# A transformer layer in float32: an order of its own for the last steps, and four pieces of work moved

## The diff under test

- A new function `finish` gives the order of everything behind the last score, in place of the two last unrolled iterations. Iteration `B - 1` leaves its Gelu of half 0 and the rounding behind it (`GE`, `HI`, `LO` of sequence `B - 2`) to it.
- The evacuation `OE` of the last group's PV tile goes from ScalarE to VectorE in every sequence, and stands behind the transposition `MT` in the list.
- Reciprocal and its write (`RCP`, `REC`) of the second half stand ahead of `QKH` and the first W2 tile.
- `FILL` of group 1 (the reads of q and k into SBUF) goes from slot 5 to slot 7.
- The second addition of W2's tile 2 (`W2E`) stands behind `MT`.
- `mm3` takes its products in another order, and the first W1 tile waits for the low part of its input only ahead of the third product.
- The low parts of the Gelu (`LO` 0 and 1) are computed on VectorE instead of GpSimd for the last two sequences.

```diff
--- before.py
+++ after.py
@@ -46,9 +46,40 @@
 SCALED = {"XU": "XUA", "XD": "XDA"}
 
 
+def finish():
+
+    y, z = B - 2, B - 1
+
+    def all_of(kind, b, *ns):
+        return [(kind, b, n) for n in ns]
+
+    def second(b, n):
+        return [("W2B", b, n), ("W2E", b, n)]
+
+    return (
+        all_of("GE", y, 0) + all_of("PV", z, 3) + all_of("OE", z, 3) + all_of("RAW", z, 3) +
+        all_of("W1", y, 5, 6) + all_of("HI", y, 0) + all_of("W1", y, 7) + all_of("LO", y, 0, 1) +
+        all_of("GE", y, 1) + all_of("SMOC", z, 1) + all_of("ON", z, 0) +
+        all_of("BIAS", y, 0, 1) + all_of("XRES", z, 0, 1) + all_of("W2", y, 0, 1, 2) + all_of("HI", y, 1) +
+        all_of("RCP", z, 1) + all_of("REC", z, 1) + all_of("RB", z, 1) + all_of("LO", y, 2, 3) +
+        second(y, 0) + second(y, 1) + all_of("ON", z, 1) +
+        all_of("WO", z, 0) + all_of("LNS", z, 0) + all_of("WO", z, 1) + all_of("LNS", z, 1) +
+        second(y, 2) + all_of("LNA", z, 0) + all_of("W2", y, 3) + second(y, 3) +
+        all_of("LNB", z, 0, 1) + all_of("XT", z, 0, 1) + all_of("LNS", y, 2, 3) + all_of("LNA", y, 1) +
+        all_of("W1", z, 0, 1) + all_of("LNB", y, 2, 3) + [("OUT", y, 0)] + all_of("W1", z, 2, 3) +
+        all_of("GE", z, 0) + all_of("BIAS", z, 0, 1) + all_of("W1", z, 4) + all_of("HI", z, 0) +
+        all_of("LO", z, 0, 1) + all_of("W1", z, 5, 6, 7) + all_of("GE", z, 1) + all_of("W2", z, 0, 1, 2) +
+        all_of("HI", z, 1) + all_of("LO", z, 2, 3) + second(z, 0) + second(z, 1) + all_of("LNS", z, 2) +
+        second(z, 2) + all_of("W2", z, 3) + second(z, 3) + all_of("LNS", z, 3) + all_of("LNA", z, 1) +
+        all_of("LNB", z, 2, 3) + [("OUT", z, 0)])
+
+
 def steps(i, static):
 
 
+
+    if static and i >= B:
+        return finish() if i == B else []
 
     out = []
 
@@ -74,8 +105,9 @@
             for n in range(5, 8):
                 gemm("W1", i - 2, n)
         elif p == 1:
-            gemm("PV", i - 1, 3)
+            put("PV", i - 1, 3)
             gemm("MT", i, 1)
+            put("OE", i - 1, 3)
             gemm("QK", i + 1, 2)
             put("HIGH", i + 1, 0)
             put("LOW", i + 1, 0)
@@ -92,15 +124,15 @@
         elif p == 3:
             put("HIGH", i + 1, 1)
             put("LOW", i + 1, 1)
-            put("QKH", i + 1, 1)
             if static and i == -1:
                 gemm("V", 0, 0)
             gemm("V", i + 1, 1)
             put("LO", i - 2, 2)
             put("LO", i - 2, 3)
-            gemm("W2", i - 2, 0)
             put("RCP", i - 1, 1)
             put("REC", i - 1, 1)
+            put("QKH", i + 1, 1)
+            gemm("W2", i - 2, 0)
             gemm("W2", i - 2, 1)
             put("RB", i - 1, 1)
             put("BIAS", i - 2, 1)
@@ -117,15 +149,17 @@
             gemm("WO", i - 1, 0)
             put("LNS", i - 1, 0)
             gemm("WO", i - 1, 1)
-            put("FILL", i + 1, 1)
         elif p == 6:
-            gemm("W2", i - 2, 2)
+            put("W2", i - 2, 2)
+            put("W2B", i - 2, 2)
             gemm("MT", i, 3)
+            put("W2E", i - 2, 2)
             gemm("W2", i - 2, 3)
             put("LNA", i - 1, 0)
             put("MROW", i, 3)
         elif p == 7:
             gemm("PV", i, 1)
+            put("FILL", i + 1, 1)
             put("RAW", i, 1)
             gemm("XT", i - 1, 0)
             gemm("XT", i - 1, 1)
@@ -171,13 +205,15 @@
             put("LNS", i - 2, 3)
             put("FILL", i + 1, 2)
         elif p == 8:
-            put("GE", i - 1, 0)
+            if not static or i < B - 1:
+                put("GE", i - 1, 0)
         elif p == 9:
             put("RAW", i, 2)
             put("LNB", i - 2, 2)
             put("LNB", i - 2, 3)
             put("OUT", i - 2)
-            put("HI", i - 1, 0)
+            if not static or i < B - 1:
+                put("HI", i - 1, 0)
 
     def last(p):
 
@@ -190,7 +226,8 @@
         elif p == 8:
             put("LNA", i - 2, 1)
         elif p == 9:
-            put("LO", i - 1, 0)
+            if not static or i < B - 1:
+                put("LO", i - 1, 0)
 
     for p in range(NU // 2):
         early(p)
@@ -419,6 +456,10 @@
 
             return x1T_hi if isinstance(b, int) and (b, n) == (0, 1) else rot_hi[:, :, :]
 
+        def lows_on(b, j):
+
+            return nc.vector if j > 1 or (isinstance(b, int) and b >= B - 2) else nc.gpsimd
+
         def low_parts(eng, b, j):
 
             half, part = j // 2, slice(2 * (j % 2), 2 * (j % 2) + 2)
@@ -574,11 +615,13 @@
             pe.wait_ge(lora_add, KD)
             pe.wait_ge(w_lo, 1)
 
-            def mm3(out, w, x):
+            def mm3(out, w, x, low=None):
 
 
                 n = len(w[0])
-                for j, (a, c) in enumerate(((0, 0), (0, 1), (1, 0))):
+                for j, (a, c) in enumerate(((0, 0), (1, 0), (0, 1))):
+                    if c and low:
+                        pe.wait_ge(*low)
                     for k in range(n):
                         mm = pe.matmul(out, w[a][k], x[c][k], start=(j == 0 and k == 0),
                                        stop=(j == 2 and k == n - 1))
@@ -720,10 +763,11 @@
                     mm.then_inc(done["XT"], 1)
                 elif kind == "W1":
                     if n == 0:
-                        pe.wait_ge(evac["XT"], 2 * b + 2)
+                        pe.wait_ge(x1h_done, 2 * b + 2)
                     mm = mm3(pm,
                              [[w[:, k, n * P:(n + 1) * P] for k in range(KD)] for w in (w1_hi, w1_lo)],
-                             [[x[:, k, :] for k in range(KD)] for x in (x1T_hi, x1T_lo)])
+                             [[x[:, k, :] for k in range(KD)] for x in (x1T_hi, x1T_lo)],
+                             (evac["XT"], 2 * b + 2) if n == 0 else None)
                     mm.then_inc(done["W1"], 1)
                 elif kind in ("W2", "W2B"):
 
@@ -814,7 +858,7 @@
                         act.activation(pT[:, slot, half * T:(half + 1) * T],
                                        ps_t[:, ST_BANK[2 * n + r], :],
                                        ACT.Exp, scale=SCALE).then_inc(exp_done, 1)
-                elif kind == "OE":
+                elif kind == "OE" and n < NG - 1:
                     act.wait_ge(done["PV"], NG * b + n + 1)
                     wait(act, raw_out, DMA * (NG * b + n))
                     act.activation(o_raw[:, :], pm, ACT.Copy).then_inc(evac["PV"], 1)
@@ -975,6 +1019,10 @@
                     dve.wait_ge(x1h_done, 2 * b + n + 1)
                     dve.tensor_tensor(x1T_lo[:, n, :], pm, x1T_hi[:, n, :].bitcast(FP32),
                                       ALU.subtract).then_inc(evac["XT"], 1)
+                elif kind == "OE" and n == NG - 1:
+                    dve.wait_ge(done["PV"], NG * b + n + 1)
+                    wait(dve, raw_out, DMA * (NG * b + n))
+                    dve.tensor_copy(o_raw[:, :], pm).then_inc(evac["PV"], 1)
                 elif kind == "RCP":
                     dve.wait_ge(sm_in, DMA * (2 * b + n + 1))
                     wait(dve, rec_out, DMA * (2 * b + n))
@@ -1028,7 +1076,7 @@
                     dve.wait_ge(w2h_done, n + 1)
                     dve.tensor_tensor(w2_lo[:, n, :], pm[:, 0:D], w2_hi[:, n, :].bitcast(FP32),
                                       ALU.subtract).then_inc(evac["DM"], 1)
-                elif kind == "LO" and n > 1:
+                elif kind == "LO" and lows_on(b, n) == nc.vector:
                     low_parts(dve, b, n)
                 elif kind in ("XU", "XD"):
 
@@ -1095,7 +1143,7 @@
                                        channel_multiplier=-1).then_inc(mask_done, 1)
                 elif kind == "LOW":
                     rot_low(pool, b, n)
-                elif kind == "LO" and n < 2:
+                elif kind == "LO" and lows_on(b, n) == nc.gpsimd:
                     low_parts(pool, b, n)
                 elif kind == "XLO":
                     x_low(pool, b)
```

## What the kernel has to compute

```python
q = rope(x @ wq + x @ Aq @ Bq * 4.0)
k = rope(x @ wk)
v = x @ wv + x @ Av @ Bv * 4.0
s = einsum("bhqd,bhkd->bhqk", q, k) / 4.0          # causal mask to -1e9
o = einsum("bhqk,bhkd->bhqd", softmax(s), v)
x1 = layernorm(x + o @ wo)
h = butterfly(x1 @ W_exp + b_exp, up_weights)       # 256 -> 1024, linear
h = gelu(h + up_bias)
y = butterfly(h, down_weights) @ W_con + b_con + down_bias
out = layernorm(x1 + y)
```

## Where the time went without the edit

| what | value |
|---|---|
| median of 3 runs | 1211.85 us (1199.22 to 1212.32) |
| the profiled execution's own time | 1196.6 us |
| its span | 1194.8 us |
| PE (TensorE matmul) busy | 1063.9 us, 89% |
| DVE (VectorE) busy | 866.6 us, 73% |
| ACT (ScalarE) busy | 730.8 us, 61% |
| POOL (GpSimd) busy | 580.5 us, 49% |
| mean granted clock of TensorE | 0.956 of full speed |
| PE busy from 600 to 870 us (steady loop) | 255.98 of 270 us, granted clock 0.99 |
| chain that ended last, by engine | PE 55%, DVE 13%, ACT 12%, issue 11%, DMA 6%, POOL 3% |

### One profiled run, no edit

One profiled execution on the slowest core, in us unless ns is written; L12 is line 12 of the kernel. 1 busy time (PEld: TensorE's weight loads), 2 busy tenths in 40 slices (PEclk: granted clock), 3 DMA queues, 4 the chain that ended last, 5 costly groups with the idle time before them and its releaser, 6 DMA issues.

```text
span 1194.8 us, 28778 instructions
## 1 busy us (share of the span) xinstructions
PE 1063.9 (89%) x8974; PEld 792.4 (66%) x8974; DVE 866.6 (73%) x1926; ACT 730.8 (61%) x1131; POOL 580.5 (49%) x571
## 2 busy tenths in 40 slices
PE   4677889899999999999999999999999998989686
PEld 3454557667676677767676777767676776766465
DVE  6688877677777777787778777777778777766333
ACT  2286667484756758494747667484847667575512
POOL 5343428354563727364554638364554638342403
PEclk9687999999999999999999999999999999989887
DMA  7774545646464655646474546646464546531201
GB/s 264 160 219 94 174 108 162 153 127 180 110 197 94 201 125 179 161 139 166 114 207 98 185 112 200 138 144 174 123 194 105 181 101 213 125 92 48 81 1 36
DMA packets 94986, 169.92 MB, mean 142 GB/s; under 512 B 14873, under 2 KB 36121, under 8 KB 94945
## 3 DMA queue, kind: packets, MB, share of 16 engines
q1 hardware_dynamic: 93888, 166.53, 50.8%
q10 hardware_dynamic: 832, 1.83, 0.4%
q0 software_dynamic: 224, 1.04, 0.3%
HBM read 92.28 MB, written 77.07 MB: 142 GB/s over the span
## 4 chain that ended last, share of the span: by engine, by line
PE 55%; DVE 13%; ACT 12%; issue 11%; DMA 6%; POOL 3%; ACTq 1%; SPq 0%; DVEq 0%; POOLq 0%
PE ps_m L583 20%; PE ps_m L736 7%; PE ps_m L703 6%; PE ps_m L631 5%; PE ps_m L712 5%; ACT pT L814 5%; PE ps_m L741 4%; PE ps_t L674 4%; DVE g_lo L427 4%; DVE m_raw L947 4%; DMA m_scr<-small 2%; PE ps_m L660 2%; POOL o_c L1107 1%; ACT L887 1%; DMA r_b<-r_scr 1%
## 5 line engine op out<-in xcount | busy, mean ns | idle before, releaser
L814 ACT ACTIVATE pT<-ps_t 128x512 f32<-128x512 f32 x640 | 330.3, 602 | 275.3 <-PE ps_t L674 274.8
L1094 POOL TENSOR_SCALAR_AFFINE_SELECT pT<-pT 128x512 f32<-128x512 f32 (+1 forms) x320 | 187.8, 590 | 381.7 <-ACT pT L814 380.1
L947 DVE TENSOR_REDUCE m_raw<-ps_m 128x1 f32<-128x512 f32 (+2 forms) x768 | 339.0, 503 | 42.1 <-PE ps_m L660 40.7
L631 PE MATMUL ps_m<-k_st,q_st 48*128 48x512 f32 (+3 forms) x1024 | 153.2, 354 | 53.0 <-DMA k_st<-qk_scr 16.0
L703 PE MATMUL ps_m<-pT,v_aug 128*32 128x512 f32 (+3 forms) x2048 | 157.5, 449 | 7.2 <-DVE m_raw L947 3.2
L631 PEld LDWEIGHTS ps_m<-k_st,q_st 48*128 48x128 f32 x1024 | 89.1, 190 | 107.8 <-issue 69.5
L583 PE MATMUL ps_m<-x1T,w_hi 128*128 128x512 f32 x512 | 144.4, 404 | 3.1 <-DVE x1T L976 2.5
L674 PE MATMUL ps_t<-q_st,k_st 50*128 50x512 f32 (+3 forms) x1024 | 126.2, 351 | 5.6 <-DMA q_st<-m_scr 3.8
L703 PEld LDWEIGHTS ps_m<-pT,v_aug 128*32 128x32 f32 x2048 | 59.3, 112 | 87.3 <-issue 77.5
L583 PEld LDWEIGHTS ps_m<-x1T,w_hi 128*128 128x128 f32 x512 | 94.6, 190 | 27.4 <-issue 3.5
L994 DVE TENSOR_TENSOR y<-ps_m,y 128x256 f32<-128x256 f32 x64 | 27.2, 425 | 94.4 <-PE ps_m L741 94.4
(11 more groups left out here) (118 smaller groups left out, 2090.4 us busy)
## 6 DMA issues: line engine op xcount, KB each, us to landing
qk_scr<-rot_hi SPq DMA_DIRECT2D x62, 512.0 KB, 3.6
q_st<-qk_scr SPq DMA_DIRECT2D x128, 192.0 KB, 4.7
k_st<-qk_scr SPq DMA_DIRECT2D x128, 192.0 KB, 5.0
qk_scr<-rot SPq DMA_DIRECT2D x32, 512.0 KB, 4.1
o_scr<-o_raw SPq DMA_DIRECT2D x64, 256.0 KB, 2.2
r_b<-in_xT SPq DMA_DIRECT2D x17, 512.0 KB, 6.2
o_c<-o_scr SPq DMA_DIRECT2D x32, 256.0 KB
r_b<-r_scr SPq DMA_DIRECT2D x32, 256.0 KB
```

The source lines that it names most:

```text
L631: return pe.matmul(scores[r][:, off:off + (qt + 1) * P], q_st[rows, pr, qt * P:(qt + 1) * P], k_st[rows, pr, 0:(qt + 1) * P], start=start, ...
L814: act.activation(pT[:, slot, half * T:(half + 1) * T], ps_t[:, ST_BANK[2 * n + r], :], ACT.Exp, scale=SCALE).then_inc(exp_done, 1)
L947: ins = dve.tensor_reduce(m_raw[:, g % 2, r, u // 2, qt:qt + 1], scores[:, off:off + (qt + 1) * P], AX.X, ALU.max, negate=True)
L1094: pool.affine_select(out=v, in_=v, compare_op=ALU.is_ge, fill=0.0, base=0, pattern=pattern, channel_multiplier=-1).then_inc(mask_done, 1)
```

## Timing with the edit

Change in run time: -3.3%.

The changed kernel takes 1167.09 us (median of 4 runs, 1164.67 to 1172.13), beside 1209.78 us before (median of 4). The ratio is 0.9669, 95% interval 0.9601 to 0.9736: 3.3% or 43 us faster. That is outside the forecast range, on the fast side.

What follows compares the result with a forecast made beforehand. The prediction took TensorE to bound the steady loop, busy 255.98 of 270 us. It summed 11 us from the loop and 12 us from the end to 23 us off 1211.85, giving 1189 us, range 1171 to 1207.

Steps and rivals of the forecast that it cites:

- The bound and the place: Steady loop: TensorE is the bound, busy 255.98 of 270 us; the change acts on two waits, 2.25 us of a sequence's 66.1.
- I expect 0.8 us of it to be saved ... over 14 sequences, 11 us: Steady loop: of the two waits' 2.25 us a sequence, 0.8 us is saved, as other waits take over part; 11 us.
- The end, 12 us: Serial chain behind the last score, TensorE busy 14.27 of 25 us at clock 0.83: the moves there together give 12 us.
- Gelu behind the last Exp: End: two table loads of 1.28 us and the Gelu leave the last Exp's way; last PV and round trip 4 to 5 us earlier.
- The layer norm ahead of the last W2 tile: End: the layer norm's aggregation, behind two W2 tiles after WO, goes ahead of the last of them; gains about 4 us.
- The low part on VectorE: End: the low part on VectorE instead of GpSimd's 2.40 us gives 1 us.
- A better filled end: End: fuller use behind the last score gives 2 us more.
- The strongest way to a slower kernel: Loop: group 1's reads land late, the copy delays score maxima, 2 us in each of 14 sequences; 1240 us; 0.03 slower by over 2%.

## Looking back

### Why the prediction was wrong

It forecast 1189 us (range 1171 to 1207) by 11 us from the steady loop and 12 us from the end. Measured were 1167 us beside 1210. The main cause of the difference is the loop, which gave 29 us: two waits of TensorE became shorter, and the clock no longer fell behind them.

**The bound and the place: right.** It said that TensorE bounds the loop and that the change acts on two of its waits: for o_raw (a score tile waits until the last PV tile has been copied out) and for o_c (WO waits for the product behind the reciprocals). Moving the copy of the last PV tile to VectorE and the reciprocals ahead of the q and k writes, and nothing else, made the kernel 23.4 us faster (1186.62 us beside 1210.00).

**"I expect 0.8 us of it to be saved ... over 14 sequences, 11 us": the step that failed.** With the moves inside the loop alone the kernel took 1176.02 us beside 1205.23, so this term was 29.2 us. Two thirds of the gain comes from the loop. The term was too small in two ways.

First, the waits. At full clock a sequence took 66.5 us before and takes 65.4 to 65.5 us after: 1.05 us instead of 0.8, or 15 us over 14 sequences. With the copy and the reciprocals moved and nothing else it took 65.6 us.

Second, a term that was left out: the clock behind the waits. The old loop dropped to half clock again and again, each time right behind a wait of TensorE: eight times in the profiled execution with only the end changed (six behind WO's wait, two behind the wait for o_raw; it was the slowest of its five executions), and with the loop changed not once. With the loop's moves but the copy, two sequences of the same 558 matmuls, each with a wait for o_raw of 1.22 us, took 65.72 us where the clock stayed and 67.09 us where it fell: one stretch cost 1.4 us.

How much this is worth over an execution is an estimate, and there are two ways to it. From the runs' mean clocks: (1 - 0.9485) x 2 x 1205 is 124 us at half clock before, (1 - 0.9605) x 2 x 1176 is 93 us with the loop's moves, 31 us less. A stretch at half clock takes at most twice as long as at full clock, so these 31 us are worth at most 16 us. From run to run: over 33 executions of the kernel before (all whose clock is on record but the slowest) the time falls by 12 us for each 0.010 of mean clock (95% interval 9 to 14). By that line the rise from 0.9485 to 0.9605 is worth 14 us, though 0.9605 lies above the highest clock of these executions, 0.955; and the four executions with the loop's moves alone lie 15 to 17 us below the line, in line with the 15 us of the waits. Together this makes 29 to 31 us, against the 29 measured. The clock's part was not measured by an experiment of its own. In seven runs the traces show such stretches right behind one of the two waits; two stretches in two runs stood behind a third wait.

**Why it could not be read from the rows it used.** The loop's granted clock in the profile of before was 0.99 to 1.00: that execution (1196.6 us) had two such stretches in the loop and was among the fastest of its kernel. The distance to the median of 1211.85 us was known, 15 us that the profile did not contain, and the forecast took the profile's loop for the typical one. Its mean clock was 0.956, that of 33 executions 0.948 in the median.

**Several waits, one effect.** Each of the two waits alone can bring the clock down. With the reciprocals moved alone (1194.38 beside 1208.19 us) the four stretches left stood behind the wait for o_raw; with the copy moved alone (1198.09 beside 1205.23 us) the three left stood behind WO's wait. With four useless matmuls put ahead of WO's wait, to keep TensorE busy, no stretch stood behind WO's wait any more, but eight stood behind the wait for o_raw in the profiled execution; over ten executions the mean clock stayed where it was (0.949 beside 0.948), and the kernel became 0.45% slower, for which the fillers' own 0.6 us in a sequence is enough. Whether the two moves give more together than one by one is not shown: together 23.4 us, one by one 7.1 and 13.8 us (by the ratios 27 beside 9 and 14), within the noise.

**The end, 12 us: right in size.** With the end alone changed the kernel took 1192.42 us beside 1205.23, 13 to 15 us less. Term by term, by the profiles: Gelu behind the last Exp was to start the last PV and the round trip 4 to 5 us earlier; PV starts 3.0 and WO 4.2 us earlier. The two table loads that left the way of the last Exp show 1.28 us each; the page "ScalarE: Activation LUTs" of the Trainium skill (section "What ACT_TABLE_LOAD costs") has about 1283 ns for a load, in agreement. It adds about 1380 ns of drain to each switch; that does not show here, as the two loads start 0.02 and 0.01 us behind the end of the instruction ahead of them. The layer norm ahead of the last W2 tile was to give 4 us; behind WO's end the normalization starts 3.2 us earlier. The low part on VectorE was to give 1 us; the pair takes 2.81 instead of 4.70 us. A better filled end was to give 2 us more; WO alone takes 3.69 us instead of 6.35, because TensorE comes to it at full clock. By the two profiles these four make 12 of the 16.9 us by which the end became shorter; the other 5 were not taken apart, and of the 16.9 us the runs show 13 to 15.

**The strongest way to a slower kernel: did not come.** The reads of group 1, two slots later, were feared to land late, and the copy to delay the score maxima, which would have ended at 1240 us. No wait for these reads shows in the loop of the changed kernel, PE's waits for m_raw stayed at 1.1 us in four sequences, and the later reads were among the three moves (with the product order and the W2 split) that made the kernel 8.8 us faster (1201.21 us beside 1210.00). The cost of the copy is seen only in waits that grew: for v_new, from 1.0 to 2.0 us in four sequences.

**What stays open.** Which of the three smaller moves (later reads, product order, W2 split) gives the 8 us: with these three alone a sequence at full clock still took 66.5 us, as before, while the mean clock rose from 0.947 to 0.952, so it looks like the clock, but the waits behind it were not followed. Also open is what the clock alone is worth by an experiment, as a fill of both waits at once was not tried, and why the clock falls behind one wait and not behind an equal one.

### What to carry to other kernels

- A wait of a microsecond on a TensorE-bound loop can cost more than its length: look at the granted clock right behind it, sequence by sequence, and count both (here 1.05 us a sequence from the waits, and 1.4 us more in each sequence in which the clock fell). If several waits can bring the clock down, price them together; taking one away can leave the stretches behind the other.
- When the profiled execution is 1% faster than the median, the missing per cent is part of the kernel. Look for it in what varies from one execution to the next, here the clock, before you take the profile's loop for the typical one.
- In a serial end, ask of each step on the chain what stands ahead of it in its engine's order without being needed: by the two profiles, a Gelu and its table loads ahead of the last Exp were worth 3 to 4 us here, and a matmul tile and its evacuation ahead of the layer norm 3 us.

### What the runs showed of the hardware

- The clock fell behind short waits: 1.62 us with TensorE busy 0.68 of the last 2.30 us, but also 1.22 us, where it was busy 1.89 of the last 2.50 us. It did not fall behind every such wait, nor behind most: in the profile of the kernel before, TensorE waited 1.21 to 1.24 us for o_raw in twelve sequences running, and the clock fell behind one of these waits; in the execution with the end alone changed, a wait of 1.71 us at 558.88 us left it at full. In the two profiles with all the loop's moves, where no wait in the loop was longer than 1.06 us, it did not fall at all. The shortest wait with a fall behind it was 0.99 us.
- One stretch at half clock cost 1.2 to 1.4 us: 67.09 us for a sequence with one beside 65.72 us without, with the same matmuls and the same wait of 1.22 us ahead; 68.3 beside 67.1 us with the fillers.
- The drops can repeat in step: with the fillers the clock fell in eight sequences running at the same place, 68.2 to 68.3 us apart, and then not again in the loop, where the sequence was 1.2 us shorter.
- A pair of low parts (128x1024 each) took 2.81 us on VectorE and 4.70 us on GpSimd. The page "GPSIMD Engine Reference" of the Trainium skill (section "4.1 Engine selection") gives GpSimd about twice VectorE's time for operations with two inputs; here it is 1.7 times.
